# Two-layer attention and state-space kernel: both sums of four heads' exponents in one bf16 matmul, operands at one SBUF offset, attention masks ahead of the scores

### Which function is being tuned?

```python
scores = einsum('bhtd,bhsd->bhts', q, k) / sqrt(HD)
scores = where(tril, scores, -inf);  att = softmax(scores)
...
dt  = softplus(dt + dt_bias);  cum = cumsum(dt * A)            # by chunk and head
Ldec = where(tril, exp(cum[:, :, :, None, :] - cum[:, :, None, :, :]), 0)
y_intra = einsum('bcijh,bcjhp->bcihp', einsum('bcihn,bcjhn->bcijh', Cc, Bc) * Ldec * dt, xc)
...
x = x + attn(ln(x));  x = x + ffn0(ln(x));  x = x + mixer(ln(x));  x = x + ffn1(ln(x))
```

### What does the change do?

In the mixer the four matmuls with `pick` (weights one-hot, moving `parts`) and the one with `unpick` (weights `parts`, moving one-hot) become one matmul: its weights are `parts` with three rows of ones added (99 rows), and its moving operand is `signs`, whose first 96 rows are the negative one-hot and whose last three rows hold a chunk's `parts`, head after head, laid into one partition each by DMA. `signs` has two buffers, filled by the queue of SyncE, a chunk in each.

In attention the masks of one head's four row blocks go ahead of the scores, as three matmuls, into banks that are all free by then; the scores add to them. Pads put the buffers of each stage at a multiple of 512 bytes in a partition, small tables go behind the large buffers, and the DMA scratch is set to 2048.

```diff
@@ attention, S @@
-                        for m, t in enumerate(ROW_ORDER):
+                        pe.wait_ge(exp_done, ST * (NQ * x.load + NQ + n))
+                        for bk, (at, blocks) in enumerate(DIAGONALS):      # [(384, 1), (256, 2), (128, 1)]
+                            pe.matmul(score[bk][:, at:at + blocks * P].rearrange("p (n t) -> p n t", n=blocks),
+                                      ident16[:], mask16[:].unsqueeze(1).to_broadcast([P, blocks, P]), start=True,
+                                      stop=False, skip_group_check=True)
+                        for t in ROW_ORDER:
                             bk, at = S_AT[t]
-                            freed = {0: 1, 1: 3, 2: 4}[bk]
-                            if t != 0:
-                                pe.wait_ge(exp_done, ST * (NQ * x.load + NQ + n - 1) + freed)
                             w = (t + 1) * P
                             product(pe, score[bk][:, at:at + w], q_hi[:, idx, t * P:(t + 1) * P],
-                                    q_lo[:, idx, t * P:(t + 1) * P], k_hi[:, b, 0:w], k_lo[:, b, 0:w], True, False)
-                            pe.matmul(score[bk][:, at + t * P:at + w], ident16[:], mask16[:],
-                                      start=False, stop=True).then_inc(score_full, 1)
+                                    q_lo[:, idx, t * P:(t + 1) * P], k_hi[:, b, 0:w], k_lo[:, b, 0:w], False, True,
+                                    skip_group_check=True).then_inc(score_full, 1)
@@ mixer_tables @@
-            dve.tensor_copy(keep["pick"][:], one_hot[:]).then_inc(cast, 1)
-            dve.tensor_scalar(keep["unpick"][:], one_hot[:, :, 0], -1.0, None, ALU.mult).then_inc(cast, 1)
+            for n in range(2):
+                dve.tensor_scalar(keep["signs"][0:96, n], one_hot[:], -1.0, None, ALU.mult).then_inc(cast, 1)
@@ mixer, buffers and start @@
-        parts = s.sb("parts", [96, SEQ], BF16)
+        parts = s.sb("parts", [99, SEQ], BF16)
...
+                pool.memset(parts[96:99], 1.0).then_inc(row_ones, 1)
@@ mixer, SyncE @@
+                def flat_rows(c):
+                    if c < 2:
+                        w.gone("d_full", NC * QUADS - QUADS * (1 - c))
+                        if c == 0:
+                            w.need("part", 4)
+                    else:
+                        w.need("d_full", QUADS * (c - 1))
+                    for r in range(3):
+                        sp.dma_start(signs[96 + r:97 + r, c % 2],
+                                     parts[32 * r:32 * r + GH, toks(c)]).then_inc(rows_in[c % 2], 16)
                 for i, (kind, n) in enumerate(loads[w.b]):
+                    if (kind, n) == ("w", 12):
+                        flat_rows(0)
+                        flat_rows(1)
...
+                flat_rows(2)
+                flat_rows(3)
@@ mixer, exponents @@
                     pe.matmul(bank, ident16[:], future16[:].unsqueeze(1).to_broadcast([P, 4, P]), start=True,
                               stop=False)
-                    pe.matmul(bank, parts[:, toks(c)], unpick[:, h0:h0 + 4].unsqueeze(2).to_broadcast([96, 4, P]),
-                              start=False, stop=False)
-                    for h in range(4):
-                        mm = pe.matmul(bank[:, h], pick[:, h0 + h, :], parts[:, toks(c)], start=False, stop=h == 3)
-                    mm.then_inc(q["d_full"], 1)
+                    if n % QUADS == 0:
+                        pe.wait_ge(rows_in[c % 2], 48 * (BATCH * NC // 2) * w.g + 48 * (NC // 2 * w.b + c // 2 + 1))
+                    pe.matmul(bank, parts[:, toks(c)], signs[:, c % 2, h0:h0 + 4, :], start=False, stop=True)\
+                      .then_inc(q["d_full"], 1)
@@ program @@
+            "to_512": s.sb("to_512", [P, 56]),
...
+            r.sb("to_512", [P, 32])
...
+            m.sb("to_512", [P, 104])
...
-    nc = bacc.Bacc("TRN2", target_bir_lowering=False, num_devices=1)
+    nc = bacc.Bacc("TRN2", target_bir_lowering=False, num_devices=1, dynamic_dma_scratch_size=2048)
```

More of the change, by code:

```diff
@@ L86, in block, with product @@
         return self.stack.enter_context(self.nc.Block())
[L89 to L93, removed]
+def product(pe, out, w_hi, w_lo, x_hi, x_lo, first, last, **kw):
+    pe.matmul(out, w_lo, x_hi, start=first, stop=False, **kw)
+    pe.matmul(out, w_hi, x_lo, start=False, stop=False, **kw)
+    return pe.matmul(out, w_hi, x_hi, start=False, stop=last, **kw)
 def load_inputs(nc, x, cos, sin, w_qkv, keep):
@@ L303, in attention @@
         o_hi, o_lo = s.sb("o_hi", [P, BATCH, REP, SEQ], F32R), s.sb("o_lo", [P, BATCH, REP, SEQ], F32R)
-        rowmax, negmax = s.sb("rowmax", [P, 2, ST]), s.sb("negmax", [P, 2, ST])
-        rowsum, rowinv = s.sb("rowsum", [P, 2, ST]), s.sb("rowinv", [P, 2, ST])
+        rowmax, negmax, rowsum, rowinv = (keep["rows"][:, n].rearrange("p (a t) -> p a t", a=2) for n in range(4))
         proj = [s.ps(f"proj{i}") for i in range(2)]
@@ L312, in attention @@
         S_AT = {3: (0, 0), 2: (1, 0), 0: (1, 384), 1: (2, 0)}
+        DIAGONALS = [(384, 1), (256, 2), (128, 1)]
         raw_q, raw_o = keep["raw_q"], s.sem("raw_o")
@@ L770, in _ @@
             dve.wait_ge(hot, 3)
-            dve.tensor_copy(keep["pick"][:], one_hot[:]).then_inc(cast, 1)
-            dve.tensor_scalar(keep["unpick"][:], one_hot[:, :, 0], -1.0, None, ALU.mult).then_inc(cast, 1)
+            for n in range(2):
+                dve.tensor_scalar(keep["signs"][0:96, n], one_hot[:], -1.0, None, ALU.mult).then_inc(cast, 1)
 def mixer(nc, keep, w_mix):
     resid, xT_hi, xT_lo, ident, ident16 = (keep[n] for n in ("resid", "xT_hi", "xT_lo", "ident", "ident16"))
-    half_pow, pick, unpick, future16, ones = (keep[n] for n in ("half", "pick", "unpick", "future16", "ones"))
+    half_pow, signs, future16, ones = (keep[n] for n in ("half", "signs", "future16", "ones"))
     NC = ST
@@ L801, in mixer @@
         o_hi, o_lo = s.sb("o_hi", [P, MT, HID], F32R), s.sb("o_lo", [P, MT, HID], F32R)
-        conv_s, norm_s = s.sb("conv_s", [P, CONVS, 5]), s.sb("norm_s", [P, MT])
         acc, act_x = s.sb("acc", [P, 2, SEQ]), s.sb("act_x", [P, 2, SEQ])
@@ L806, in mixer @@
         gateT = s.sb("gateT", [P, MT, SEQ])
-        cum_s, dt_s, total_s = s.sb("cum_s", [P, NC, 6, GH]), s.sb("dt_s", [P, NC, GH]), s.sb("total_s", [P, NC, GH])
-        rest_s, grow_s, chunk_s, late_s = (s.sb(n, [P, NC, GH]) for n in ("rest_s", "grow_s", "chunk_s", "late_s"))
-        skip_s = s.sb("skip_s", [P, GH])
-        parts = s.sb("parts", [96, SEQ], BF16)
+        parts = s.sb("parts", [99, SEQ], BF16)
         cb = s.sb("cb", [P, 2, P])
@@ L821, in mixer @@
         square, square_sum = s.sb("square", [P, MT // 2, P]), s.sb("square_sum", [P, 2, P])
+        cum_s, dt_s, total_s = s.sb("cum_s", [P, NC, 6, GH]), s.sb("dt_s", [P, NC, GH]), s.sb("total_s", [P, NC, GH])
+        rest_s, grow_s, chunk_s, late_s = (s.sb(n, [P, NC, GH]) for n in ("rest_s", "grow_s", "chunk_s", "late_s"))
+        skip_s = s.sb("skip_s", [P, GH])
+        conv_s, norm_s = s.sb("conv_s", [P, CONVS, 5]), s.sb("norm_s", [P, MT])
         mean_square, rstd = s.sb("mean_square", [P, 1]), s.sb("rstd", [P, 1])
@@ L857, in mixer @@
         raw_in = [s.sem(f"raw{i}") for i in range(2)]
+        rows_in = [s.sem(f"rows{i}") for i in range(2)]
         def loads_of(b):
@@ L935, in raw_rows @@
             return raw[:, no % 2].rearrange("p k c -> p (k c)")
-        zeroed = s.sem("zeroed")
+        zeroed, row_ones = s.sem("zeroed"), s.sem("row_ones")
         with nc.Block() as block:
@@ L942, in _ @@
                 pool.memset(y[:], 0.0).then_inc(zeroed, 1)
+                pool.wait_ge(zeroed, 1)
+                pool.memset(parts[96:99], 1.0).then_inc(row_ones, 1)
+                pool.wait_ge(row_ones, 1)
                 pool.memset(gateT[:, :, toks(NC - 1)], 0.0)
@@ L1143, in step @@
                         w.gone("d_full")
-                        act.activation(parts[:], T[0:96, :], ACT.Copy).then_inc(q["part"], 1)
+                        act.activation(parts[0:96], T[0:96, :], ACT.Copy).then_inc(q["part"], 1)
                     if n in (4, 5):
@@ L1526, in step @@
                 w.gone("new_full")
-                dve.tensor_tensor(remains, T[0:96, :], parts[:], ALU.subtract).then_inc(q["remain"], 1)
+                dve.tensor_tensor(remains, T[0:96, :], parts[0:96], ALU.subtract).then_inc(q["remain"], 1)
                 taps(3, 3)
@@ L1778, in program @@
             "half": s.sb("half", [P, TT]),
+            "to_512": s.sb("to_512", [P, 56]),
         }
         with Scope(nc, "rope") as r:
+            keep["mask16"], keep["rows"] = r.sb("mask16", [P, P], BF16), r.sb("rows", [P, 4, 2 * ST])
+            r.sb("to_512", [P, 32])
             keep["cos"], keep["sin"] = r.sb("cos", [P, SEQ]), r.sb("sin", [P, SEQ])
-            keep["mask16"] = r.sb("mask16", [P, P], BF16)
             keep["stage"], keep["raw_q"] = r.sb("stage", [P, KT, (REP + 2) * HD]), r.sem("raw_q")
@@ L1792, in program @@
```

(4 more changed lines are left out.)

### What does the profiler show before the change?

One profiled execution on the slowest core, in us unless ns is written; L12 is line 12 of the kernel. 1 busy time (PEld: TensorE's weight loads), 2 busy tenths in 40 slices (PEclk: granted clock), 3 DMA queues, 4 the chain that ended last, 5 costly groups with the idle time before them and its releaser, 6 DMA issues. The chain is left out here.

```text
span 3478.0 us, 52555 instructions
## 1 busy us (share of the span) xinstructions
PE 3222.4 (93%) x16700; PEld 2558.2 (74%) x16700; DVE 1962.9 (56%) x3062; ACT 1548.0 (45%) x3028; POOL 1330.4 (38%) x940
## 2 busy tenths in 40 slices
PE   6999999999797799999999999989989999999798
PEld 5878787787676567767767767767767767767586
DVE  5566666566442365575466465565565575566441
ACT  3566555555221535435534535435435435534220
POOL 3343433342122344344344344444344344344221
PEclk9999999999898899999999989999999999999899
DMA  1000000000110211211111201211211201211011
GB/s 61 31 30 30 27 21 12 30 30 1 42 50 13 67 32 43 62 31 43 62 32 42 62 28 46 58 33 44 59 33 43 62 31 43 65 30 36 31 47 45
DMA packets 66555, 138.29 MB, mean 40 GB/s; under 512 B 7008, under 2 KB 8416, under 8 KB 65312
## 3 DMA queue, kind: packets, MB, share of 16 engines
q1 hardware_dynamic: 66336, 135.53, 12.7%
HBM read 133.41 MB, written 2.10 MB: 39 GB/s over the span
## 5 line engine op out<-in xcount | busy, mean ns | idle before, releaser
L993 POOL TENSOR_TENSOR mx_w_lo<-mx_raw,mx_w_hi 128x512 fp32r<-128x512 f32 x288 | 371.3, 1292 | 434.2 <-ACT mx_w_hi L1064 434.2
L981 POOL TENSOR_TENSOR mx_u_lo<-mx_u,mx_u_hi 128x512 fp32r<-128x512 f32 x130 | 173.6, 1337 | 384.4 <-ACT mx_u_hi L1049 384.4
L1311 PE MATMUL mx_Y<-mx_x_dt,mx_pairs 128*128 128x64 f32 x2048 | 285.3, 285 | 8.2 <-DVE mx_pairs L1463 8.2
L1049 ACT ACTIVATE mx_u_hi<-mx_u 128x512 fp32r<-128x512 f32 x130 | 82.0, 631 | 439.9 <-DVE mx_u L1399 439.9
L1311 PEld LDWEIGHTS mx_Y<-mx_x_dt,mx_pairs 128*128 128x128 f32 x2048 | 263.8, 201 | 11.0 <-DVE mx_pairs L1463 10.4
L1006 POOL TENSOR_TENSOR mx_skip_x<-mx_x_tok,mx_skip_s 128x1024 f32<-128x1024 f32 x64 | 149.1, 2330 | 296.5 <-DVE mx_y L1482 198.3
L365 POOL TENSOR_TENSOR at_by_cos<-at_by_cos,at_by_sin 128x512 f32<-128x512 f32 x80 | 103.2, 1290 | 366.3 <-DVE at_by_sin L507 366.3
L91 PE MATMUL mx_O<-mx_o_hi,mx_u_lo 128*128 128x512 f32 x520 | 223.0, 429 | 21.3 <-DVE mx_mean_square L1411 21.3
L1429 DVE SCALAR_TENSOR_TENSOR mx_acc<-mx_A,mx_conv_s,mx_acc 128x511 f32<-128x511 f32 (+2 forms) x192 | 143.5, 747 | 148.5 <-ACT mx_acc L1083 144.0
L1064 ACT ACTIVATE mx_w_hi<-mx_raw 128x512 fp32r<-128x512 f32 x288 | 178.4, 625 | 105.5 <-DMA mx_raw<-in_w_mix 104.7
L1429 DVE SCALAR_TENSOR_TENSOR mx_acc<-mx_Y,mx_conv_s,mx_acc 128x511 f32<-128x511 f32 (+2 forms) x192 | 143.6, 748 | 130.1 <-ACT mx_acc L1083 125.6
(11 more groups left out here) (228 smaller groups left out, 9154.9 us busy)
## 6 DMA issues: line engine op xcount, KB each, us to landing
mx_raw<-in_w_mix SPq DMA_DIRECT2D x352, 256.0 KB, 2.6
rope_stage<-in_w_qkv SPq DMA_DIRECT2D x8, 1536.0 KB, 6.3
f_raw<-in_L_gu SPq DMA_DIRECT2D x20, 512.0 KB, 3.2
rope_stage<-in_w_o SPq DMA_DIRECT2D x8, 1024.0 KB, 5.4
f_d_raw<-in_L_d SPq DMA_DIRECT2D x20, 256.0 KB, 3.0
keep_resid<-in_x SPq DMA_DIRECT2D x1, 2048.0 KB, 8.5
out<-keep_resid SPq DMA_DIRECT2D x1, 2048.0 KB, 7.4
f_raw<-in_L_gu_tail SPq DMA_DIRECT2D x2, 384.0 KB, 3.5
```

What stands on the lines that cost most here:

```text
L981: pool.tensor_tensor(u_lo[:, m], u[:, m], u_hi[:, m].bitcast(F32), ALU.subtract)\
L993: pool.tensor_tensor(w_lo[:, n % WS], raw[:, load_no(w.b, "w", n) % 2], w_hi[:, n % WS].bitcast(F32), ALU.subtract).then_inc(q["w_lo"], 1)
L1311: mm = pe.matmul(Y[k // 2][:, at:at + HW], pairs[:, n % PS, h], x_dt[:, col:col + HW], start=True, stop=True)
```

### How fast was the old version?

| | |
|---|---|
| time, median of 3 | 3487.85 us |
| profiled execution: own time, span | 3479.68 us, 3478.0 us |
| mean granted TensorE clock | 0.964 |
| busy: TensorE, its weight loads, VectorE, ScalarE, GpSimd | 93%, 74%, 56%, 45%, 38% |
| 512-column fp32r products, mean duration: feed-forward up (moving xT) | 400 ns (L93) |
| the same, feed-forward down (moving d_hi) | 389 ns (L93) |
| the same, scores of attention (moving k_hi) | 401 ns (L93) |

### Faster or slower?

The kernel now needs 2.5% less time.

The changed kernel takes 3400.75 us (median of 4 runs, 3396.26 to 3404.74) against 3487.52 us: a ratio of 0.9751, 95% interval 0.9734 to 0.9768, 86.8 us less. The profiled execution took 3399.09 us, with a span of 3397.4 us and a mean granted clock of 0.959 (0.964 in the one of before).

The account below looks back on a forecast made before the run. The prediction took TensorE to bound the kernel, busy for 93% of the span. 3488 - 42 (quads) - 13 (masks) = 3433 us, and a little for the offsets: 3428 us, between 3380 and 3460.

Parts of the forecast that it names:

- the offsets: Products with xT: a common buffer offset was put at zero; 11 ns each would be 63 us, left as room below.
- The quads: Mixer: four 128-column matmuls go from each of 256 quads, 56 us of TensorE work, 42 us counted as gain.
- The clock: Mixer: shorter quads starve TensorE into half clock in one more chunk per step; 75 us lost, some 3508 us; slower: 0.05.
- The masks: Attention: masks first take away about three gaps of 0.08 us per head, 0.2 us in 64 heads, 13 us.
- The transfers of rows: Mixer: the DMAs of rows are issued well ahead of use and stay off the path; no cost counted.

### Why was the prediction right, and which term of it failed?

The forecast was 3428 us, between 3380 and 3460; 3400.75 us were measured, 27 us less than the number. The direction and two of the three terms held. The term that failed is the offsets, put at zero with 5 us taken off in the end that no row gives. That the time lies within the range is no merit of the number: the range was drawn down to 3380 to leave room for the offsets. The main cause of the 86.8 us is less work on TensorE, which was busy for 3222.4 us before and 3115.6 us after, from two large parts and a small one: the mixer's quads without their four small matmuls (51 us less with that alone), weights and moving operands at one offset (54 us less with that alone, of which some 20 us go with a higher granted clock, see below), and the masks ahead of the scores (25 us less with that alone, of which the trace shows 11.3 us).

- **The quads: forecast 42 us, right in size.** Four small matmuls of 0.22 us in each of 256 quads were to go, 56 us, and a quarter of it was to be lost in the wait for VectorE's product ahead of a quad. With this part alone the kernel took 51 us less (interval 35 to 63 us, from 0.9821 to 0.9901 of 3492.69 us). In the trace the quads' matmuls take 59 us less, summed from start to start (174 to 115 us in the whole change), and with the quads alone the mixer's stage is 41 us shorter. Some was given back, as foreseen, but mostly elsewhere: the waits for VectorE's product ahead of a quad, where the forecast put all of the loss, grew by 3.1 us, those for its mean square by 4.0, for its product ahead of the matmuls that apply it to x by 8.9, for its sum by 4.4 us. That the loss came near the quarter allowed for is in part luck.
- **The clock: the rival was there, in small.** It was feared that starved quads would leave TensorE at half clock for 75 us of extra time. Summed over the records of the granted clock, the mixer spent 138 us at 1.2 GHz before and 168 us both after and with the quads alone: 30 us more, so about 15 us of lost time by estimate (half of it, if all of it was work), partly in the waits above. In the windows by stage (engines' busy time, then PEclk), the mixer of the kernel before and of the changed one, it is the fall from 0.97 to 0.96:

```profile
1150.00:3257.00 2107.00, 1998.58 (x10532) 1554.19 (x10532) 1247.40 (x1790) 955.81 (x1676) 921.43 (x627) 0.97 0.15 45
```

```profile
1130.00:3179.00 2049.00, 1917.22 (x9508) 1509.11 (x9508) 1255.80 (x1790) 954.00 (x1676) 921.42 (x627) 0.96 0.16 47
```

  TensorE's busy time in it falls by 81 us, the stage by 58 us. The low clock stands by the waits. In the changed kernel 3.1 us of waiting in the output product are followed by products at half rate, 0.43 us apart:

```profile
1992.48 0.76 PE L91 MATMUL mx_O<-mx_o_hi,mx_u_lo 128*128 128x512 f32 x1 [3.12 <-DVE mx_mean_square L1434]
1993.05 0.63 PE L92 MATMUL mx_O<-mx_o_lo,mx_u_hi 128*128 128x512 f32 x1
1993.47 0.63 PE L93 MATMUL mx_O<-mx_o_hi,mx_u_hi 128*128 128x512 f32 x1
1993.90 0.63 PE L91 MATMUL mx_O<-mx_o_hi,mx_u_lo 128*128 128x512 f32 x1
```

  In the kernel before, this wait was 2.6 us long, and the stretch at 1.2 GHz around it lasted 3.4 us in all eight places; in the changed kernel it lasts 6.8 us in six of the eight.

- **The masks: forecast 13 us, right in the trace.** About 0.2 us was to go in each of 64 heads. The three products behind a short mask start 261, 144 and 201 ns ahead of their successors before and 178, 60 and 172 ns with the masks first, and attention is 11.3 us shorter with the masks alone. The median time says 22 us by the ratio (15 to 28 us), which the trace does not bear out; a part of it, some 5 us, goes with a clock that was granted a little higher (0.961 against 0.960 at the medians).
- **The transfers of rows: right.** They were to stay off the path: no wait of TensorE names them, and they land 1.7 us after issue.
- **The offsets: forecast zero, wrong.** With the pads and moved buffers alone the kernel took 54 us less (interval 43 to 64 us); in the trace 31 us are in the mixer and 2.1 and 3.3 us in the two feed-forwards, of which neither is touched otherwise. Not all of the 54 us is quicker products: counting (1 - granted clock) of each execution's time as lost, the kernel before lost 140 us and this one 119 us, so some 20 us by this estimate go with the clock, and the 33.5 us between the two profiled executions, whose clocks are nearly equal, are the better measure of the offsets. In the changed kernel, moving xT 32 bytes away from the other buffers cost 29.5 us against 256 bytes. The 5,600 or so products with xT that ran at the full clock with no wait behind them, at a mean distance of 236.8 against 232.8 ns, make some 23 us of it; the rest stands beside 21 us more at 1.2 GHz (314 against 293 us in the traces), of which half, some 11 us, would be lost by estimate. The forecast had seen the sign of it, 400 against 389 ns for products of one shape, and threw it away because the score products of attention, which have both operands at one offset, also took 401 ns. That was the error: the scores still take 401 ns in the changed kernel, where everything lies at one offset, so they are slow for a reason of their own, which is open, and were no evidence against the offset. The third product of a score with 512 columns, before and after (busy us, mean ns, idle us before):

```profile
L93 PE MATMUL at_score<-at_k_hi,at_q_hi 128*128 128x512 f32 x64 | 25.6, 401 | 0.0
```

```profile
L93 PE MATMUL at_score<-at_k_hi,at_q_hi 128*128 128x512 f32 x64 | 25.7, 401 | 0.0
```

  The 11 ns would have given too much, besides: 400 and 389 ns are means that hold products at half clock, and the medians are 395 and 389 ns. The 6 ns between these, or the 233 against 227 ns from start to start, make some 34 us over 5,700 products, where the forecast's own reckoning of the term came to 63 us. The products that shared an offset and did run at 227 ns from start to start, feed-forward down and the output of attention, stood in the same trace.

The parts do not add up at the medians: 51 + 54 + 25 = 130 us against 87 us for the whole. The stages of the traces do: 39.2 + 35.9 + 11.5 = 86.6 us over the four stages against 81.1 us, the difference being in the mixer, which gives 40.9 + 30.9 us apart and 58.2 us together; attention gives 11.3 us by the masks and 16.3 us together. In the mixer shorter products, like shorter quads, meet waits that don't shrink: TensorE waits 8.4 us for ScalarE's activated x in the changed kernel, against 3.9 us before and 2.3 us with the quads alone. Most of the difference at the medians goes, by an estimate, with the clock. Three times a part is taken from the kernel before, whose 12 runs there, at a clock of 0.960, have a median 13 us above its profiled execution at 0.964; and the clock differs between the parts (0.957 to 0.961 with the quads alone, 0.963 to 0.968 with the offsets alone). With (1 - granted clock) of each time taken off, the parts are 51, 31 and 16 us, 98 us together, against 88 us for the whole change (with all buffers shifted alike, on the same chip).

The Trainium skill's page "SBUF — State Buffer", section "Operand start alignment", asks that an operand start at a multiple of its element size, which every kernel here does, and says of this rule that it is about legality, not speed. It gives no price for an offset, so the 29.5 us for 32 bytes stand by the runs alone.

### What carries over to other kernels?

Where weights and moving operand are of the 4-byte type of these products (fp32r) and a long run of 512-column products bounds the time, start both at the same offset modulo 256 bytes (0 and 256 bytes apart are what was measured): it cost a few pads here and gave 5 to 7 ns in 227 for most products; a product that is still slow then, as the scores of attention here, may have another limit. To judge such an effect, compare distances between starts at one clock, not mean durations, look for the cleanest pair of groups, and compare runs at like clocks: of the 54 us that the offsets seemed to give alone, some 20 us went with the clock. One group that doesn't fit is no proof against an effect. A short matmul that can't cover the next weight load costs more than its own length (0.08 us behind a 128-column mask, which takes 0.04 us from start to start where a load of weights takes 0.19 us), so batch such matmuls or put them where nothing large follows.

### What did the runs show of the hardware?

- The distance between 512-column fp32r products at the full clock depends on the offset between the weights and the moving operand: 227 ns at 0 and 256 bytes apart (feed-forward up, mixer projections, mixer output), 232 to 234 ns at 32, at 288 (416 and 128), at 320 (352 and 32) and at 96 bytes (32 and 128). Other distances, 128 and 64 among them, do not occur, and why it is so is not shown.
- Where both lie is of no account in the mixer's and attention's output: 128, 160 and 416 bytes past a multiple of 512 give the same 227 ns. The second product of the values is an exception: 236 ns with both at 160, 227 ns with both at 128, 384 or 416. Why is open.
- The bf16 matmuls of a quad, with 512 columns, start 216 and 220 ns apart (medians), with 96 or 99 rows alike, while the fp32r products take 227 ns at best. The Trainium skill's page "TensorE: Matmul & The Clock Gate", section "Back-to-back issue gap", gives about 216 ns for 512 columns at the full clock as the gap of single matmuls, and about 131 ns for a stream of weight loads and matmuls. The trace agrees with the first for the bf16 matmuls; the medians here show nothing near the second.
